# Cross attention: sums directly behind values, a different split of PSUM banks, and another way to invert the last sums

**Profile.** One profiled execution on the slowest core, in us unless ns is written; L12 is line 12 of the kernel. 1 busy time (PEld: TensorE's weight loads), 2 busy tenths in 40 slices (PEclk: granted clock), 3 DMA queues, 4 the chain that ended last, 5 costly groups with the idle time before them and its releaser, 6 DMA issues. The chain is left out here.

```text
span 2240.3 us, 32184 instructions
## 1 busy us (share of the span) xinstructions
PE 2043.8 (91%) x9864; PEld 1550.9 (69%) x9864; DVE 1480.1 (66%) x2207; ACT 1262.5 (56%) x2501; POOL 883.0 (39%) x695
## 2 busy tenths in 40 slices
PE   6977999999999996995999999999996799996798
PEld 4866788888888884784888888888884333331677
DVE  5875776776777674783877776776763777661653
ACT  3545665665665661553765665665662477774432
POOL 1333543543543532232535535535533123321532
PEclk9998999999999997997999999999998699998899
DMA  3214221222221203224312213311211978872523
GB/s 117 73 72 149 75 72 42 75 84 81 79 70 47 71 29 105 87 85 145 90 53 56 80 55 95 94 56 52 80 38 52 259 209 240 228 203 83 164 85 103
DMA packets 199419, 220.23 MB, mean 98 GB/s; under 512 B 18848, under 2 KB 125472, under 8 KB 199328
## 3 DMA queue, kind: packets, MB, share of 16 engines
q1 hardware_dynamic: 199328, 219.13, 33.1%
HBM read 176.61 MB, written 42.47 MB: 98 GB/s over the span
## 5 line engine op out<-in xcount | busy, mean ns | idle before, releaser
L958 DVE SCALAR_TENSOR_TENSOR s_cb<-s_b_hs,convp,s_cb 128x510 f32<-128x510 f32 (+2 forms) x384 | 286.7, 747 | 359.0 <-ACT s_cb L852 341.2
L917 POOL TENSOR_TENSOR s_h_lo<-s_hf,s_h_hi 128x512 fp32r<-128x512 f32 x128 | 170.5, 1332 | 401.0 <-ACT s_h_hi L861 400.3
L852 ACT ACTIVATE s_cb<-s_b_hs,convp 128x512 f32<-128x512 f32 x128 | 99.2, 775 | 299.5 <-PE s_b_hs L182 298.8
L902 POOL TENSOR_TENSOR s_w_lo<-s_raw,s_w_hi 128x512 fp32r<-128x512 f32 x128 | 194.4, 1539 | 172.2 <-ACT s_w_hi L819 171.7
L1487 DVE TENSOR_REDUCE x_mx<-x_b_s 128x1 f32<-128x512 f32 x256 | 167.9, 684 | 72.3 <-PE x_b_s L1321 71.8
L838 ACT ACTIVATE s_lm<-s_csl,cs 128x128 f32<-128x128 f32 x512 | 199.9, 390 | 0.0
L1424 ACT ACTIVATE x_pt<-x_b_t 128x512 f32<-128x512 f32 x256 | 148.8, 597 | 76.9 <-PE x_b_t L1334 73.1
L182 PE MATMUL s_b_hs<-x_hi,s_w_hi 128*128 128x512 f32 x512 | 141.5, 399 | 34.5 <-POOL s_w_lo L902 29.0
L754 PE MATMUL s_b_out<-s_o_hi,s_h_hi 128*128 128x512 f32 x512 | 152.3, 419 | 19.0 <-DVE acc L946 19.0
L525 DVE SCALAR_TENSOR_TENSOR b_cb<-b_pin,convp,b_cb 128x510 f32<-128x510 f32 (+2 forms) x192 | 142.8, 745 | 38.4 <-ACT b_cb L465 28.7
L1321 PE MATMUL x_b_s<-x_stack_k,x_stack_q 96*128 96x512 f32 x256 | 123.8, 492 | 33.7 <-DMA x_stack_q<-query_lo 19.7
(11 more groups left out here) (174 smaller groups left out, 4700.2 us busy)
## 6 DMA issues: line engine op xcount, KB each, us to landing
s_raw<-in_winT SPq DMA_DIRECT2D x128, 256.0 KB, 4.0
s_csl<-decay_rows SPq DMA_DIRECT2D x128, 256.0 KB, 3.7
s_raw<-in_woutT SPq DMA_DIRECT2D x64, 256.0 KB, 4.0
cbt_rows<-b_cbt SPq DMA_DIRECT2D x16, 768.0 KB, 3.5
s_cbt<-cbt_rows SPq DMA_DIRECT2D x32, 384.0 KB, 6.3
b_raw<-in_winT SPq DMA_DIRECT2D x32, 256.0 KB, 4.2
x_stack_k<-key_hi SPq DMA_DIRECT2D x32, 256.0 KB, 4.2
x_stack_q<-query_hi SPq DMA_DIRECT2D x32, 256.0 KB, 5.8
```

Source lines behind the costliest of these rows:

```text
L902: pool.tensor_tensor(w, src, hi.bitcast(F32), ALU.subtract).then_inc(lo_ok, 1)
L917: pool.tensor_tensor(h_lo[:, s2 // HPG, s2 % HPG, :], hf[:, s2 % 2, :], h_hi[:, s2 // HPG, s2 % HPG, :].bitcast(F32), ALU.subtract).then_i ...
L958: dve.scalar_tensor_tensor(out=o, in0=two(b_hs[s % 2][:, :])[:, :, 0:S - d], scalar=sh.convp[:, bass.ds(j, 1), CTAPS - 1 - d], in1=o, op0= ...
```

**Starting point.**

| what | value |
|---|---|
| time, median of 3 (lowest, highest) | 2242.19 us (2238.92, 2243.8) |
| the profiled execution: its time, its span | 2243.37 us, 2240.3 us |
| maxima products, first and last start | 1740.8 and 2026.4 us |
| one step, from one turning of the maxima to the next (1869.50 to 1887.14) | 17.64 us |
| PE busy in 1868 to 1964 us, with a granted clock of 1.00 | 94.59 of 96 us |
| ACT and VectorE busy in the same stretch | 72.02 and 67.33 us |

**Task.**

```python
def _L0_xattn_ref(q, k, v):          # q: normalised x, k = v = ctx_2048
    b, d, m = q.shape                # 8, 256, 512
    h = 8
    qh = q.reshape(b * h, d // h, m) # 64 heads of 32 x 512
    kh = k.reshape(b * h, d // h, -1)
    vh = v.reshape(b * h, c // h, -1)
    qk = jnp.einsum('bdm,bdn->bmn', qh, kh) * scale
    sm = jax.nn.softmax(qk, axis=-1)
    ret = jnp.einsum('bmn,bcn->bcm', sm, vh)
    return ret.reshape(b, c, m)
x = x + _L0_xattn_ref(_layernorm(x), ctx_2048, ctx_2048)
```

**Patch.** The sums products are issued directly behind the values products of the same quarter, so that each step has four merged groups, each behind four pairs of maxima and scores, in place of eight groups. The maxima get three PSUM banks and the scores two (two and three before), with the waits that belong to them. The turning of the maxima (PE) moves from position 2 to 3 of the step, ACT's copies of the turned maxima from positions 3 to 6 to 4 to 7, its reading of the values from 10 to 11, and its split of the query rows from 11 to 13. For the last of the 16 items the way through DRAM is left out: VectorE inverts the sums in place in two halves, POOL scales and adds each half, and each half is stored by itself.

```diff
@@ -1066,6 +1066,7 @@
     HH = P // XD
     NM = KT * HH
     HALF_M = NM // 2
+    LAST = NS * ROUNDS - 1
     NF = HH * E // P
     PARTS = 3
     PK = PARTS * XD
@@ -1097,8 +1098,8 @@
         pv = sb("pv", [P, 2, E], F32)
         o = sb("o", [P, 2, E], F32)
 
-        b_s = [ctx.enter_context(nc.psum_tensor(f"{n}b_s{i}", [P, 512], F32)) for i in range(2)]
-        b_t = [ctx.enter_context(nc.psum_tensor(f"{n}b_t{i}", [P, 512], F32)) for i in range(3)]
+        b_s = [ctx.enter_context(nc.psum_tensor(f"{n}b_s{i}", [P, 512], F32)) for i in range(3)]
+        b_t = [ctx.enter_context(nc.psum_tensor(f"{n}b_t{i}", [P, 512], F32)) for i in range(2)]
         b_turn = ctx.enter_context(nc.psum_tensor(n + "b_turn", [P, 512], F32))
         b_m = b_turn[:, 0:256].bitcast(BF16).rearrange("p (j c) -> p j c", j=KT)
         b_pv = ctx.enter_context(nc.psum_tensor(n + "b_pv", [P, 512], F32))
@@ -1144,9 +1145,17 @@
 
         def bank(m):
 
-            return b_t[1 if m == NM - 1 else m % 3]
+            return b_t[m % 2]
 
         def before_bank(m):
+
+            return m - 1
+
+        def maxima_bank(m):
+
+            return b_s[1 if m == NM - 1 else m % 3]
+
+        def before_maxima(m):
 
             return {0: -3, 1: 0, 2: -1, NM - 1: NM - 2}.get(m, m - 2)
 
@@ -1215,8 +1224,8 @@
 
                 def step(g, s, first=False, last=False, tail=False):
                     k = NS * g + s
-                    old = known(first, s, 3) and not (tail and s >= 3)
-                    if known(first, s, 4) and not (tail and s >= 4):
+                    old = known(first, s, 3) and not (tail and s >= 2)
+                    if known(first, s, 4) and not (tail and s >= 3):
                         load_inverses(back(g, s, 4, NS))
                     if old:
                         store_sums(back(g, s, 3, NS))
@@ -1255,9 +1264,13 @@
                 strips(0, 0)
                 store_parts(0, 1)
                 load_rows(0, 2)
-                straight(step, NS, ROUNDS, 4)
+                straight(step, NS, ROUNDS, 3)
                 for i in range(2):
-                    sp.wait_ge(o_st[i], 16 * NS * ROUNDS // 2)
+                    c = slice(i * E // 2, (i + 1) * E // 2)
+                    sp.wait_ge(o_ok, LAST + i + 1)
+                    sp.dma_start(sh.d_x2[LAST * P:(LAST + 1) * P, c], o[:, LAST % 2, c]).then_inc(o_st[LAST % 2], 16)
+                sp.wait_ge(o_st[0], 16 * NS * ROUNDS // 2)
+                sp.wait_ge(o_st[1], 16 * (NS * ROUNDS // 2 + 1))
 
             @block.gpsimd
             def _(pool):
@@ -1306,7 +1319,17 @@
                     invert(0, s)
                     low(1, 0, s)
                     low(0, 0, s)
-                straight(step, NS, ROUNDS, 4)
+                straight(step, NS, ROUNDS, 3)
+                p = LAST % 2
+                pool.wait_ge(pv_rd, LAST + 1)
+                pool.wait_ge(o_st[p], 16 * (LAST // 2))
+                pool.wait_ge(x1_ld[p], 16 * (LAST // 2 + 1))
+                for i in range(2):
+                    c = slice(i * E // 2, (i + 1) * E // 2)
+                    pool.wait_ge(recip_ok, LAST + i + 1)
+                    pool.tensor_tensor(o[:, p, c], pv[:, p, c], rsum[:, p, c], ALU.mult).then_inc(scaled_ok, 1)
+                    pool.wait_ge(scaled_ok, LAST + i + 1)
+                    pool.tensor_tensor(o[:, p, c], o[:, p, c], x1[:, p, c], ALU.add).then_inc(o_ok, 1)
 
             @block.tensor
             def _(pe):
@@ -1316,9 +1339,9 @@
                     if m == 0:
                         for w in range(2):
                             pe.wait_ge(stack_ld[w][s], 16 * PARTS * (g + 1))
-                    if m >= 2 or known(first, s, 1):
-                        pe.wait_ge(max_ok, NM * k + m - 1)
-                    pe.matmul(b_s[m % 2][:, :], stack[0][0:PK, s, i, j * P:(j + 1) * P], stack[1][0:PK, s, i, :],
+                    if m >= 3 or known(first, s, 1):
+                        pe.wait_ge(max_ok, NM * k + before_maxima(m))
+                    pe.matmul(maxima_bank(m)[:, :], stack[0][0:PK, s, i, j * P:(j + 1) * P], stack[1][0:PK, s, i, :],
                               start=True, stop=True).then_inc(s_ok, 1)
 
                 def scores(k, s, first, d, m):
@@ -1329,7 +1352,7 @@
                         pe.wait_ge(nm_ok, HH * (k - d) + h + 1)
                         if h == 0 and first:
                             pe.wait_ge(ones_set, ps + 1)
-                    if m >= 3 or known(first, s, d + 1):
+                    if m >= 2 or known(first, s, d + 1):
                         pe.wait_ge(exp_ok, NM * (k - d) + before_bank(m))
                     pe.matmul(bank(m)[:, :], stack[1][:, ps, h, i * P:(i + 1) * P], stack[0][:, ps, h, :],
                               start=True, stop=True).then_inc(t_ok, 1)
@@ -1367,14 +1390,12 @@
                         at = slot(g, s, first, tail, j)
                         if at:
                             scores(k, s, first, *at)
-                        if j % HH in (1, 3):
+                        if j % HH == 2:
                             d, i = (2, j // HH + 1) if j < 3 * HH else (1, 0)
                             if known(first, s, d) and not (tail and s >= d):
-                                if j % HH == 1:
-                                    values(k, g, s, first, d, i)
-                                else:
-                                    sums(k, s, first, d, i)
-                        if j == 2 and known(first, s, 1) and not (tail and s >= 1):
+                                values(k, g, s, first, d, i)
+                                sums(k, s, first, d, i)
+                        if j == 3 and known(first, s, 1) and not (tail and s >= 1):
                             pe.wait_ge(part_ok, NPART * k)
                             if known(first, s, 2):
                                 pe.wait_ge(nm_ok, HH * (k - 1))
@@ -1424,15 +1445,15 @@
                             act.activation(pt[:, i, h, :], bank(m)[:, :], ACT.Exp, scale=SCALE).then_inc(exp_ok, 1)
                         if j == 1 and more:
                             high(1, *ahead(g, s, 2))
-                        if 3 <= j < 3 + HH and known(first, s, 1) and not (tail and s >= 1):
-                            h = j - 3
+                        if 4 <= j < 4 + HH and known(first, s, 1) and not (tail and s >= 1):
+                            h = j - 4
                             act.wait_ge(m_ok, k)
                             act.activation(stack[0][PK:, (s - 1) % NS, h, :], b_m[XD * h:XD * (h + 1), :, :].rearrange(
                                 "p j c -> p (j c)"), ACT.Copy).then_inc(nm_ok, 1)
-                        if j == 11 and more:
+                        if j == 13 and more:
                             high(0, *ahead(g, s, 2))
                         if known(first, s, 2) and not (tail and s >= 2):
-                            if j == 10:
+                            if j == 11:
                                 read_values(k, s, first)
                             if j == 12:
                                 read_sums(k, g, s, first)
@@ -1484,9 +1505,9 @@
                         if not tail:
                             i, j = m // KT, m % KT
                             dve.wait_ge(s_ok, NM * k + m + 1)
-                            dve.tensor_reduce(mx[:, j, i:i + 1], b_s[m % 2][:, :], AX_X, ALU.max).then_inc(
+                            dve.tensor_reduce(mx[:, j, i:i + 1], maxima_bank(m)[:, :], AX_X, ALU.max).then_inc(
                                 max_ok, 1)
-                        if known(first, s, 3) and not (tail and s >= 3) and m == 13:
+                        if known(first, s, 3) and not (tail and s >= 2) and m == 13:
                             invert(g, s, first)
                         if more:
                             t = ahead(g, s, 2)
@@ -1525,7 +1546,13 @@
                 for s in range(2):
                     normalise(0, s)
                 dve.wait_ge(mrow_set, 1)
-                straight(step, NS, ROUNDS, 3)
+                straight(step, NS, ROUNDS, 2)
+                p = LAST % 2
+                dve.wait_ge(sum_rd, LAST + 1)
+                dve.wait_ge(scaled_ok, LAST - 1)
+                for i in range(2):
+                    c = slice(i * E // 2, (i + 1) * E // 2)
+                    dve.reciprocal(rsum[:, p, c], ssum[:, p, c]).then_inc(recip_ok, 1)
 
 
 def experts(nc, sh):
```

**Outcome.** New time over old: 1.0018, so close to no change.

| | before | changed |
|---|---|---|
| time, median of 20 runs each (lowest, highest) | 2242.09 us (2234.19, 2246.6) | 2244.88 us (2241.61, 2250.5) |
| ratio to before, 95% interval | | 1.0018 [1.0009, 1.0026] |
| the profiled execution: its time, its span | 2243.37 us, 2240.3 us | 2242.89 us, 2241.0 us |
| an undisturbed step (TensorE, turning to turning) | 17.64 us | 18.50 us |

A forecast was written before the change was run, and what follows sets the result against it. TensorE was taken as the limit in steady steps; 7 us more in the full steps, 3 us more at the last scores and 7.5 us less at the end gave about 3 us more, 2245 us; range 2233 to 2256 us.

The forecast's parts named there:

- steps with maxima and scores: 14 full steps: each grows from 17.64 us to about 18.2 us, some 7 us more in all.
- last scores, without maxima: Last scores products, with no maxima beside them: they wait for exponential results in the same way, about 3 us more.
- end, from the last sums read to the experts' first load: Last item, ahead of the experts: 11.0 us falls to about 3.5 us, 7.5 us less, all on the path.
- merging saves time: Values and sums groups: merging spares a tile shape change and a drain; a merged group takes 1.86 us.
- The gain of a whole unhindered burst: Four unhindered pairs with their merged group: about 3.9 us in place of 4.24 us, 0.3 us less, four times a step.
- two score banks make scores products of a burst wait for ScalarE: Fourth scores product waits for the second's exponential, starting about 2.0 us in; the burst lasts 4.2 us, cancelling the gain.
- three banks had hidden the copies: In two bursts a step, ACT's 0.59 us copies between exponentials, hidden by three banks, now cost 0.5 us each.
- the 3.5 us for inverting in place: Last item: inverting in place, two halves pipelined over VectorE and GpSimd, takes about 3.5 us from sums to store.
- The strongest way to a slower time: Every burst: copies hold the scores, 1.2 us a step more, about 2256 us; slower by over 0.2% had chance 0.37.

**Why the prediction came out as it did.**

The forecast was 2245 us; 2244.88 us was measured. That the number was met is luck in part: the mechanism of the loss was foreseen, but its size, the size of the gain at the end and a gain at the start were not, and the errors nearly cancel.

| stretch of the attention, us | forecast | measured |
|---|---|---|
| start, up to the first scores product | 0 | -3.3 |
| steps with maxima and scores | +7 | +9.5 |
| last scores, without maxima | +3 | +3.5 |
| end, from the last sums read to the experts' first load | -7.5 | -6.3 |
| sum | +2.5 | +3.4 |

The main cause of the slower time is the merging of values and sums into one group while the scores have only two PSUM banks. Without the merging, and with the positions that moved with it put back, the kernel takes 2229.53 us, 15.4 us less than with it; the new split of the banks and the new end together are a gain of half a per cent (0.9951 of before). In the steps neither the order nor the banks cost anything alone. On the old order an undisturbed step takes 17.64 us with three score banks and 17.63 us with two. With merged groups it takes 18.50 us with two; with three, and with values and sums added up in one bank that is read earlier, it takes 17.14 us. So merging saves 0.5 us a step where the scores have room, and two banks in place of three take back 1.36 us, with an unknown share of the earlier reading in it. The granted clock does not explain the loss: its mean over the profiled execution was 0.967 in the changed kernel and 0.963 before.

Point by point, with a burst for the stretch from one merged group to the next, four pairs of maxima and scores products with their group:

- That merging saves time was right. The group itself was sized well: it holds TensorE for 1.85 us (1.86 us was estimated), against twice 0.99 us. The gain of a whole unhindered burst was forecast at 0.3 us (3.9 us); with three score banks a burst of 4.10 us was measured, 0.14 us less than 4.24 us with the groups apart. The Trainium skill, "TensorEngine Tiling (Array Packing)", section "Key Properties", says that a change of the tiling mode, not of the tile alone, drains the engine; the 0.13 us that the merged group saves agrees with it.
- That two score banks make scores products of a burst wait for ScalarE was right: the trace has the third and the fourth 0.14 us behind an exponential's end. The step was under-sized, 0.55 us more forecast and 0.86 us measured, and this is a slip in the sum: bursts of 4.2 us in place of 4.24 us, and 0.5 us more in two of them, make a step of about 18.5 us, where 18.2 us was written. Two bursts did grow, by 0.46 and 0.43 us, but only the first holds copies of the maxima (0.59 us each); in the second ScalarE reads the values and the sums, which the prediction left out. That three banks had hidden the copies is not wholly so: before, the burst with them took 4.54 us, against 4.26 and 4.27 us of the two next.
- Over 14 full steps 0.86 us would be 12.0 us; the stretch grew by 9.5 us. Four steps of the kernel before took 18.0 to 18.6 us already, since VectorE stood 1.8 to 2.3 us there before inverting sums on their way through DRAM, and in the changed kernel these four take 18.5 to 18.7 us.
- The last scores, with no maxima beside them, were forecast at 3 us more; the stretch that they fill is 3.5 us longer.
- The end was over-sized: 7.5 us less was forecast, 6.3 us measured in the traces, and 6.5 us when only the end was changed. The step that failed is the 3.5 us for inverting in place; it takes 5.0 us, since the two inversions of 128x256 take 3.37 us.
- What the prediction did not have at all is the start. In the first step there are no scores, and the maxima alone feed TensorE, at a granted clock of 0.50 (the lower of its two levels, 1.2 GHz). With two banks TensorE stops for VectorE after every second maxima product; with three the first scores product comes 3.3 us earlier. All five kernels with three banks for the maxima took 21.2 to 21.4 us up to it, all three with two banks 24.6 to 24.7 us. The new banks alone on the old order give 2234.68 us, 0.9968 of before.
- The strongest way to a slower time was put at 2256 us, from 1.2 us more in each step; the same sum gives about 2254 us for it.

That the third score bank could not simply be added is a matter of room: two and three banks for the products, one each for turning, values and sums make eight. The Trainium skill, "PSUM — Partial Sum Buffer", section "Specifications (TRN2)", gives eight banks for each partition, which agrees with what this kernel allots. Giving the banks back to the scores only moves the wait: merged groups with two banks for the maxima and three for the scores take 2262.17 us, with TensorE waiting for VectorE.

Nor is a third score bank the whole answer: with it and the merged groups the kernel took 2233.71 us, still more than the 2229.53 us of the old order with two.

What stays open: how much of the 15.4 us belongs to the moved copies and readings and how much to the merging, since they were put back together; and whether the next limit, VectorE waiting for sums on their way through DRAM (up to 2.33 us before, up to 3.51 us with three score banks), would go away with an inversion in place in every step.

**What to carry to other kernels.**

Before small groups are merged to save changes of tile shape, count the products that then follow one another without a pause, and set the consumer's time for one, with its start and its release (here 0.44 + 0.60 + 0.14 = 1.18 us), against the producer's time for as many products as there are banks (here one scores product every 0.47 us: 0.94 us for two banks, 1.41 us for three). A change with several parts deserves a run of each part: here two parts gained over 6 us each when run alone, and the third lost more than both. Where an engine works in order, look for an input that comes through DRAM ahead of its main work: here the steps grew with the wait for it, and the more so in the kernel with the faster steps.

**What the runs showed of the hardware.**

- An inversion on VectorE took far more for each column than a maximum: 128x256 took 1.70 to 1.75 us (two in 3.37 us), 128x16 took 0.25 us, while a maximum over 128x512 took 0.64 us within a row of several (1.29 us for two). The inversions read SBUF and the maxima PSUM; no run takes the two apart.
- A stall of TensorE of some 2 us in otherwise full steps was followed by products of 0.63 us in place of 0.40 us, and the mean granted clock of the 20 us around it was 0.91; with merged groups and the old banks it was 0.83 around a stall of 3.39 us, in an early step of 24 us.
- Between the end of an exponential in ScalarE and the start of the product that waited for its bank lay 0.14 us, in a step of the changed kernel as with three score banks.
